# Householder tridiagonalisation written out step by step, its reflectors multiplied out afterwards, with the layer normalisation interleaved by count

### What is the reference?

```python
h = jnp.maximum(_layernorm(x, axis=-1), 0.0)          # x: (128, 120, 1024)
degv = A.sum(axis=0) + A.sum(axis=1) - jnp.diagonal(A)
Ln = dinv[:, None] * (jnp.diag(degv) - A) * dinv[None, :]     # dinv = degv ** -0.5
_, U = jnp.linalg.eigh(Ln)                            # (120, 120)
agg = jnp.einsum('vn,bvd->bnd', U, features)
out = jax.nn.relu(agg @ W1 + b1) @ W2 + b2            # W1: (1024, 128), W2: (128, 1024)
...
f_div_C = jax.nn.softmax(f, axis=-1)
...
z = w_y + x
return jnp.einsum('nv,bvd->bnd', U, z) + z            # and x + that
```

### What does the change do?

The steps are written out for TensorE, VectorE and GpSimd instead of looping, so that every address is a constant and step k works on columns k to 119 only. The gathered transformation is no longer updated in every step: the reflectors are stored as columns and multiplied out once, over 19 small turns, through a triangular factor that is inverted by doubling in seven levels. The sign and shift of a reflector move from VectorE to GpSimd, and the next column is formed from PSUM ahead of the update of the matrix. TensorE's share of the normalisation is cut into pieces, six per sample, of which 3.9 are placed per step, and the rest after the product that opens the eigenvalue search; the grid count stands ahead of sample 91. The power of the layer norm is taken for 64 samples at a time, and its factor is applied when the main stage fetches a sample.

```diff
+            def shift(k):
+
+                pool.wait_ge(u_ready, k + 1)
+                chain(pool.tensor_scalar(sc[:, SGN:SGN + 1], u[:, 1:2], 0.0, 2.0, ALU.is_ge, ALU.mult))
+                chain(pool.tensor_scalar(sc[:, SGN:SGN + 1], sc[:, SGN:SGN + 1], -1.0, None, ALU.add))
+                pool.wait_ge(s2_ready, k + 1)
+                chain(pool.tensor_tensor(sc[:, ROOT:ROOT + 1], sc[:, S2:S2 + 1], sc[:, 11:12], ALU.pow))
+                pool.tensor_tensor(sc[:, DU:DU + 1], sc[:, SGN:SGN + 1], sc[:, ROOT:ROOT + 1], ALU.mult).then_inc(du_ready, 1)
+                pool.tensor_scalar(sc[:, GATE:GATE + 1], sc[:, XN:XN + 1], TINY, -1.0, ALU.is_gt, ALU.mult).then_inc(gate_ready, 1)
+
+            for k in range(STEPS):
+                shift(k)
...
+            def rstds(a, z):
+
+                pool.wait_ge(sq_done, z)
+                chain(pool.tensor_scalar(rstd[0:N, a:z], rstd[0:N, a:z], 1.0 / D, LN_EPS, ALU.mult, ALU.add))
+                pool.tensor_tensor(rstd[0:N, a:z], rstd[0:N, a:z], colA[:, 10:11].to_broadcast([N, z - a]),
+                                   ALU.pow).then_inc(rstd_done, 1)
+            rstds(0, B // 2)
...
-                pool.tensor_copy(pst[0:NO, par, :], P1[0:NO, bass.ds(b * H, H)]).then_inc(pst_sb, 1)
+                pool.tensor_tensor(pst[0:NO, par, :], P1[0:NO, bass.ds(b * H, H)],
+                                   rstd[0:NO, bass.ds(b, 1)].to_broadcast([NO, H]), ALU.mult).then_inc(pst_sb, 1)
...
-            rounds(act, 4, STEPS, slot)
-            for k in range(STEPS, B + 4):
+            rounds(act, 4, WY_SLOT, slot)
+            for k in range(WY_SLOT, B + 4):
                 slot(k, k % 2)
+                if k < WY_SLOT + WY_STEPS:
+                    factor(k - WY_SLOT)
...
+            def norm_piece(i):
+
+
+                t, j = i // 6, i % 6
+                if j < 2 and t < B:
+                    transposes(t, j)
+                if j >= 2 and 0 <= t - 2 < B:
+                    product(t - 2, j - 2)
+
+            def reflect(k, placed, wanted):
+                L = N - k
+                par = k % 2
+                cu = cs[:, par, N - k:2 * N - k]
+                pe.wait_ge(a_ready, k + 1)
+                mm(ps_row[:, k:N], ident[0:N, k + 1:k + 2], QA[:, k:N], start=True, stop=True).then_inc(row_ready, 1)
+                pe.wait_ge(xcol_ready, k + 1)
+                mm(ps_y[:, k:N], xcol[:, par:par + 1], QA[:, k:N], start=True, stop=True).then_inc(y_ready, 1)
+                behind = max(placed, wanted - LN_BEHIND)
+                for i in range(placed, behind):
+                    norm_piece(i)
+                pe.wait_ge(w_ready, k + 1)
+                mm(ps_up[0:N, k:N], cu, zw[:, k:N], start=True, stop=False)
+                mm(ps_up[0:N, k:N], zw[:, :], cu[:, k:N], start=False, stop=True).then_inc(up_ready, 1)
+                mm(ps_V[0:N, 128 + k:129 + k], cu, ones[0:1, 0:1], start=True, stop=True).then_inc(c_kept, 1)
+                for i in range(behind, wanted):
+                    norm_piece(i)
 
             pe.wait_ge(params, 16 * PARAMS)
-            for k in range(4):
-                slot(k, k % 2)
-            rounds(pe, 4, STEPS, slot)
-            for k in range(STEPS, B + 3):
-                slot(k, k % 2)
+            done = 0
+            for k in range(STEPS):
+                wanted = max(0, (k - LN_LEAD) * LN_RATE[0] // LN_RATE[1])
+                reflect(k, done, wanted)
+                done = wanted
...
+                elif i < 16:
+                    level, late_half = (i - 2) // 2, (i - 2) % 2
+                    x = wyX if level else ident[:, :]
+                    y = wyY if level else ident[:, :]
+                    if not late_half:
+                        pe.wait_ge(wy_mask, level + 1)
+                        pe.wait_ge(wy_sb, WY_G + 1 + 3 * level)
+                        mm(ps_V[:, 0:128], wyL, x, start=True, stop=True).then_inc(wy_ps, 1)
+                    else:
+                        pe.wait_ge(wy_sb, WY_G + 2 + 3 * level)
+                        mm(ps_V[:, 128:256], ident[:, :], x, start=True, stop=False)
+                        mm(ps_V[:, 128:256], y, wyP, start=False, stop=True)
+                        mm(ps_V[:, 256:384], ident[:, :], y, start=True, stop=False)
+                        mm(ps_V[:, 256:384], wyP, y, start=False, stop=True).then_inc(wy_ps, 1)
...
+            for i in range(done, (B + 2) * 6):
+                if i % 6 == 0 and 0 <= i // 6 - WY_SLOT - 1 < WY_STEPS - 1:
+                    factor(i // 6 - WY_SLOT - 1)
+                if i == GRID_AT * 6:
+                    pe.wait_ge(grid_below, 1)
+                    mm(ps_up[0:N, 0:1], MJ[:, :], ones[:, 0:1], start=True, stop=True).then_inc(grid_count, 1)
+                norm_piece(i)
...
-            mm(ps_up[0:N, 0:N], QA[:, 0:N], VT[:, :], start=True, stop=True)
-            mm(ps_up[0:N, N:2 * N], VT[:, :], QA[:, 0:N], start=True, stop=True).then_inc(pe_out, 1)
+            mm(ps_up[0:N, 0:N], QA[:, N:2 * N], VT[:, :], start=True, stop=True)
+            mm(ps_up[0:N, N:2 * N], VT[:, :], QA[:, N:2 * N], start=True, stop=True).then_inc(pe_out, 1)
...
+            def norm(size):
+
+
+                need(did(dve.tensor_tensor_reduce(sqj[:, 0:size - 2], u[:, 2:size], u[:, 2:size], 1.0, TINY, ALU.mult,
+                                                  ALU.add, s_(XN))))
                 STT(out=s_(S2), in0=u[:, 1:2], scalar=u[:, 1:2], in1=s_(XN), op0=ALU.mult, op1=ALU.add).then_inc(s2_ready, 1)
-                mark(TS(s_(GATE), s_(XN), TINY, -1.0, ALU.is_gt, ALU.mult))
-                mark(TS(s_(GATE2), s_(XN), TINY, -2.0, ALU.is_gt, ALU.mult))
-                mark(TS(s_(M2), u[:, 1:2], 0.0, 2.0, ALU.is_ge, ALU.mult))
-
-            step(dve.tensor_copy(u[:, 1:N], QA[0:1, N + 1:2 * N]))
-            row_rest(row_norm())
-            lead = n[0]
-
-            def reflect(k, par):
-                n[0] = 0
-                base[0] = (k * PER) + lead
-                dve.wait_ge(rows_ready, k + 1)
-                i_row = did(dve.tensor_copy(row1[:, 0:2 * N], ps_row))
-                dve.wait_ge(root_ready, k + 1)
-                need(0)
-
-                i_du = did(STT(out=s_(DU), in0=s_(M2), scalar=-1.0, in1=s_(ROOT), op0=ALU.add, op1=ALU.mult))
-                need(i_du)
+
+            dve.tensor_copy(u[:, 1:N], QA[0:1, 1:N]).then_inc(u_ready, 1)
+            dve.wait_ge(u_ready, 1)
+            norm(N)
+
+            def reflect(k):
+                L = N - k
+                par = k % 2
+                cu = cs[:, par, N:2 * N]
+                dve.wait_ge(row_ready, k + 1)
+                i_row = did(dve.tensor_copy(row1[:, k:N], ps_row[:, k:N]))
+                dve.wait_ge(du_ready, k + 1)
                 i_u = did(T(u[:, 1:2], s_(DU), u[:, 1:2], ALU.add))
                 dve.wait_ge(y_ready, k + 1)
                 need(i_row)
-
-                i_z = did(STT(out=zw[:, 0:2 * N], in0=row1[:, 0:2 * N], scalar=s_(DU), in1=ps_y, op0=ALU.mult, op1=ALU.add))
+                i_z = did(STT(out=zw[:, k:N], in0=row1[:, k:N], scalar=s_(DU), in1=ps_y[:, k:N], op0=ALU.mult, op1=ALU.add))
                 need(i_u)
-                i_uu = did(STT(out=s_(UU), in0=u[:, 1:2], scalar=u[:, 1:2], in1=s_(XN), op0=ALU.mult, op1=ALU.add))
+                i_uu = did(STT(out=srow[:, k:k + 1], in0=u[:, 1:2], scalar=u[:, 1:2], in1=s_(XN), op0=ALU.mult, op1=ALU.add))
                 need(i_z)
-                i_dot = did(STT(out=sqj[:, 0:N], in0=u[:, :], scalar=1.0, in1=zw[:, bass.ds(k + N, N)], op0=ALU.mult,
-                                op1=ALU.mult, accum_out=s_(AC)))
+                i_dot = did(STT(out=sqj[:, 0:L], in0=u[:, 0:L], scalar=1.0, in1=zw[:, k:N], op0=ALU.mult, op1=ALU.mult,
+                                accum_out=s_(AC)))
                 need(i_uu)
-                i_rec = did(dve.reciprocal(s_(REC), s_(UU)))
+                i_rec = did(dve.reciprocal(s_(REC), srow[:, k:k + 1]))
+                dve.wait_ge(gate_ready, k + 1)
                 need(i_rec)
-                i_ac = did(TS(s_(AC), s_(AC), s_(REC), s_(GATE), ALU.mult, ALU.mult))
-                i_cu = did(TS(cu[:, bass.ds(k, N)], u[:, :], s_(REC), s_(GATE2), ALU.mult, ALU.mult))
+                i_rg = did(T(s_(RG), s_(REC), s_(GATE), ALU.mult))
+                need(i_rg)
+                i_ac = did(T(s_(AC), s_(AC), s_(RG), ALU.mult))
+                late(dve, c_kept, k - 1)
+                i_cu = did(TS(cu[:, 0:L], u[:, 0:L], s_(RG), 2.0, ALU.mult, ALU.mult))
                 need(i_ac)
-                STT(out=zw[:, bass.ds(k + N, N)], in0=u[:, :], scalar=s_(AC), in1=zw[:, bass.ds(k + N, N)],
-                    op0=ALU.mult, op1=ALU.add).then_inc(zw_ready, 1)
-                need(i_cu)
-
-                dve.wait_ge(zw_ready, k + 1)
-                i_n = did(STT(out=rown[:, 1:N], in0=zw[:, bass.ds(k + N + 2, N - 1)], scalar=cu[:, bass.ds(k + 1, 1)],
```

(127 more changed lines are left out.)

150 lines of the change are left out of this document (65 added, 85 removed).

### What did one profiled run look like?

One profiled execution on the slowest core, in us unless ns is written; L12 is line 12 of the kernel. 1 busy time (PEld: TensorE's weight loads), 2 busy tenths in 40 slices (PEclk: granted clock), 3 DMA queues, 4 the chain that ended last, 5 costly groups with the idle time before them and its releaser, 6 DMA issues.

```text
span 3560.7 us, 69190 instructions
## 1 busy us (share of the span) xinstructions
PE 3253.1 (91%) x16195; PEld 2560.6 (72%) x16195; DVE 2433.3 (68%) x6489; ACT 2420.8 (68%) x4353; POOL 1940.0 (54%) x2075
## 2 busy tenths in 40 slices
PE   6999998101999999999999999999999999999997
PEld 4777777100777777777777777777777777777775
DVE  6888885798666666666666666666666666666664
ACT  6999999100667666676676666667667667666775
POOL 3333332000566666666666666666666666666665
PEclk9999999655999999999999999999999999999998
DMA  3343343000122222222222222222222222222222
GB/s 94 104 105 102 103 105 105 12 0 1 51 76 69 73 70 76 73 67 78 72 67 77 68 72 72 73 73 68 77 73 67 78 68 71 73 73 73 68 77 67
DMA packets 111521, 255.54 MB, mean 72 GB/s; under 512 B 47500, under 2 KB 49797, under 8 KB 111493
## 3 DMA queue, kind: packets, MB, share of 16 engines
q1 hardware_dynamic: 111493, 255.25, 26.2%
HBM read 190.69 MB, written 63.44 MB: 71 GB/s over the span
## 4 chain that ended last, share of the span: by engine, by line
PE 75%; issue 12%; DVE 7%; POOL 5%; POOLq 1%; ACT 1%; DMA 0%; ACTq 0%; DVEq 0%; SPq 0%
PE ps_M L673 8%; PE ps_M L675 8%; PE ps_M L674 8%; PE ps_S L750 7%; PE ps_E L673 7%; PE ps_O L673 7%; PE ps_E L674 7%; PE ps_O L675 7%; PE ps_E L675 7%; PE ps_O L674 7%; PE ps_M L734 3%; POOL sc L439 2%; DVE ST L980 1%; POOL rstd L424 1%; PE ps_S L755 1%
## 5 line engine op out<-in xcount | busy, mean ns | idle before, releaser
L464 POOL TENSOR_TENSOR p_lo<-p,p_hi 128x512 fp32r<-128x512 f32 x1024 | 1387.4, 1355 | 942.0 <-ACT p_hi L584 940.2
L579 ACT ACTIVATE p<-ps_E 128x512 f32<-128x512 f32 x1024 | 614.2, 600 | 331.9 <-PE ps_E L675 307.0
L1228 DVE TENSOR_REDUCE nmx<-ps_S 128x1 f32<-128x512 f32 x1024 | 658.0, 684 | 127.1 <-PE ps_S L750 125.1
L584 ACT ACTIVATE p_hi<-p 128x512 fp32r<-128x512 f32 x1024 | 647.0, 632 | 32.6
L673 PE MATMUL ps_E<-o_hi,Q_hi 123*128 123x512 f32 x1024 | 426.9, 417 | 0.0
L673 PE MATMUL ps_O<-p_hi,v_hi 128*121 128x512 f32 x1024 | 406.7, 397 | 4.0 <-POOL p_lo L464 4.0
L675 PE MATMUL ps_O<-p_lo,v_hi 128*121 128x512 f32 x1024 | 406.4, 397 | 0.0
L674 PE MATMUL ps_O<-p_hi,v_lo 128*121 128x512 f32 x1024 | 404.5, 395 | 0.0
L674 PE MATMUL ps_E<-o_hi,Q_lo 123*128 123x512 f32 x1024 | 404.4, 395 | 0.0
L675 PE MATMUL ps_E<-o_lo,Q_hi 123*128 123x512 f32 x1024 | 403.8, 394 | 0.0
L1208 DVE TENSOR_REDUCE gf<-ps_M 128x256 f32<-128x512 f32 x256 | 177.1, 692 | 262.7 <-PE ps_M L675 262.7
(11 more groups left out here) (314 smaller groups left out, 6331.7 us busy)
## 6 DMA issues: line engine op xcount, KB each, us to landing
rbc<-r_dram SPq DMA_DIRECT2D x128, 484.0 KB
xin<-in_x_dram SPq DMA_DIRECT2D x128, 480.0 KB, 4.2
xt<-in_x_dram SPq DMA_DIRECT2D x128, 480.0 KB, 5.0
out_dram<-y SPq DMA_DIRECT2D x128, 480.0 KB, 3.7
o_hi<-mrow SPq DMA_DIRECT2D x256, 2.0 KB
dcol<-y SPq DMA_DIRECT2D x128, 4.0 KB, 2.0
r_dram<-rcol SPq DMA_DIRECT2D x128, 4.0 KB, 1.4
W1s<-in_L_gnn_W_dram SPq DMA_DIRECT2D x1, 512.0 KB, 4.2
```

The source lines that it names most:

```text
L464: pool.tensor_tensor(p_lo[:, c % 4, :], p[:, c % 4, :], p_hi[:, c % 4, :].bitcast(F32), ALU.subtract).then_inc(plo_sb, 1)
L579: act.activation(p[:, c % 4, :], ps_E[c % 2][:, :], ACT.Exp).then_inc(p_sb, 1)
L584: act.activation(p_hi[:, c % 4, :], p[:, c % 4, :], ACT.Copy).then_inc(phi_sb, 1)
L1228: dve.tensor_reduce(nmx[:, c:c + 1], ps_S[SBANK[c]][:, :], AX.X, ALU.max, negate=True).then_inc(max_sb, 1)
```

### How long did it take before?

| | |
|---|---|
| Time, median of 3 | 3561.37 us (3560.35 to 3562.79) |
| Profiled execution, its time and its span | 3562.9 us, 3560.7 us |
| First product of a step starts, last step's work on VectorE ends | 22.20 us, 588.96 us |
| VectorE goes on with the eigenvalues (line 938) | 639.37 us |
| Input of the grid count on TensorE (line 1024) complete | 695.8 us |
| TensorE transposes the eigenvectors (line 661), first product of the main stage | 867.42 us, 875.00 us |
| Window 100 to 574 us: busy of PE, DVE, ACT, POOL | 466.2, 385.9, 447.2, 157.9 us |
| TensorE's granted clock: 100 to 574, 560 to 700, 700 to 1000 us | 1.00, 0.78, 0.68 |

### What was predicted before the run?

Prediction: 118 steps bound by VectorE's chain with a GpSimd trip, nearly at ScalarE's pace, then a TensorE-bound main stage. 85 + 50 - 17 - 8 = 110 us less, so 3452 us, 8 times in 10 between 3420 and 3495 us.

### Faster or slower?

Change in run time: -4.3%.

| | before | after |
|---|---|---|
| Time, median | 3561.19 us (3560.35 to 3562.79) | 3407.47 us (3402.98 to 3414.81) |
| Ratio | | 0.9572 (95%: 0.956 to 0.9584) |
| Profiled execution: time, span | 3562.9, 3560.7 us | 3414.81, 3412.6 us |
| Step 0's last row operation starts (VectorE) | 25.33 us | 23.10 us |
| Mean period of the 118 steps | 4.79 us | 3.92 us |

The change took 153.7 us off, against a forecast of 109. The profiled execution is the slowest of the four, and its span is 148.1 us shorter. That splits as follows: 2.2 us at the start, 104.0 in the steps (563.6 us from 25.33 to 588.96, 459.6 us after), 49.7 in the wait behind them (50.4, now 0.8), 9.5 us lost in the search (228.1 to 237.6), 0.2 lost in the setup of the main stage and 1.9 won in the main stage itself, which nothing in the change explains.

What follows compares the result with a forecast made beforehand.

Steps and rivals of the forecast that it cites:

- The wait behind the steps goes: Behind the 118 steps: VectorE's wait of 50.4 us for ten left-over samples on TensorE disappears, 50 us less.
- A step falls to 4.05 us: In the 118 steps: each goes from 4.80 us to an estimated 4.05 us, about 85 us less.
- The forecast's own 478 us: The 118 steps: their estimated total at 4.05 us each.
- constant addresses: In each step: about 0.1 us less at several links of VectorE's dependent chain.
- Halving the width: In each step: half the mean width takes some 0.06 us from each of eight links.
- Moving sign and shift to GpSimd: In each step: costs back about 0.2 us.
- ScalarE stops pacing: In the steps: ScalarE does 0.65 of a sample per step, 2.85 us, so it no longer sets the pace.
- That nothing else would come of the lower rate: In the steps: fewer samples per step only free ScalarE; the sum has no term for TensorE's clock.
- 5.5 us a step: Slower case: TensorE's pieces wait for ScalarE or code fetch lags; about 3620 us; slower by over 0.2% given 0.04.
- 17 us given back to the samples beside the search: Eigenvalue search: 53 samples and 19 factor turns take some 245 us, normalisation ends last, 17 of the 50 us lost.
- 8 at its end: End of the search: GpSimd's power over 64 columns may add a few us; the sum subtracts 8 us.
- The main stage is left as it was: Main stage, behind the first 875 us: bound by TensorE and nearly unchanged, as GpSimd has slack there.

### Why was the prediction right in direction and too small?

The main cause of the measured gain of 153.7 us (3561.19 to 3407.47 us) is in two parts. The 118 steps went from 4.79 to 3.92 us each, 104 us in all, since they now work on one matrix of shrinking width instead of a pair 240 columns wide, at a rate of samples that ScalarE can keep beside them. And the left-over samples moved behind the product that opens the eigenvalue search, into time that TensorE and ScalarE had spent waiting for VectorE; with that order alone changed in the kernel before, the time fell by 48.2 us, from 3564.09 to 3515.86 us.

The forecast was 110 us, 38 less than the 148.1 us between the profiled executions: 19 of the 38 lie in the steps, 15 in what was to be given back in the eigenvalue search, and 4 at the start and in the main stage, for which it had no term.

**The wait behind the steps goes, 50 us: right.** VectorE's wait for the product that opens the search was 50.4 us and is 0.8 us.

**A step falls to 4.05 us, 85 us in all: the term that was mis-sized, by 19 us.** The measured mean is 3.92 us and 104 us. (The forecast's own 478 us stood for 89 less, not 85, so part of the miss was arithmetic.) Its parts fared differently, and that their sum came near is partly luck: constant addresses gave 0.4 us a step less than the sum needs, and the transformation, which it left out, gave 0.33 us.
- Constant addresses were to give about 0.1 us at several links; 4.80 less 4.05, less 0.48 for the width and plus 0.2 for GpSimd, leaves 0.47 us for them. With the steps of the kernel before merely written out, the mean went from 4.79 to 4.73 us and the time from 3564.1 to 3556.1 us: 0.07 us for the whole step. Two links of VectorE's chain did fall, from 0.50 to 0.36 us and from 0.57 to 0.43, but the step did not follow, as the path over TensorE was as long: it had eight transposes of a sample between the update and the next row product, which started 0.47 us after the matrix was ready and 2.15 us after VectorE's row update, with the loop and without. What constant addresses are worth in the new step, which has no such wait for whole samples, no run shows.
- Leaving the gathered transformation out of the step was not a term of the sum at all. It is a large one: with this work, which the result needs, left out of the written-out steps, and nothing else changed, the mean went from 4.73 to 4.40 us and the time from 0.9978 to 0.9875 of the kernel before, 37 us less. The forecast counted only the halving of 120 columns to 60, not the 240 to 120 ahead of it.
- Halving the width was put at 0.06 us for each of eight links, 0.48 us. With the kernel after held at 120 columns, its steps take 4.25 us at TensorE's full clock, and the shrinking ones 4.07 us at 100 columns and 3.38 us at the end, about 0.5 us less in the mean; with the slow stretches the means are 4.52 and 3.92 us. This part was right. By the Trainium skill, page "VectorE: DVE Perf Modes", section "The TRN2 errata", a VectorE operation pays a fixed cost per instruction beside its elements; the trace agrees, as the row update takes 0.33 us at 120 columns and 0.20 us at 3. So narrowing pays about 1 ns per column and link, and the rest stays.
- Moving sign and shift to GpSimd was put at 0.2 us of loss. No run isolates it. In the trace of the kernel after, VectorE waits for the shift in 41 of 118 steps, 10.9 us in all or 0.09 us per step, behind waits of 53.7 us for TensorE's row product.

The means of the five kernels, from one trace each, add up: 4.79 to 4.73 (8 us over 117 periods), to 4.40 without the transformation (38 us), to 4.52 for the new step at full width, order and count (13 us back), to 3.92 with shrinking widths (70 us), 103 us in all. The 13 us are the clock's: at the full clock the new step takes 4.25 us at full width, less than the 4.38 us at which one sample per step held the old one, but its slow periods add 32 us, some 3 of them at the start. So these are the worths of the parts in this order of changes, and each of the last two holds some of the clock in it.

**ScalarE stops pacing at 0.65 of a sample per step: right, and needed.** In the kernel after ScalarE is busy for 297.9 of 400 us. With the transformation left out but one sample per step kept, ScalarE was busy for 400.00 of 400 us and the steps stood at 4.38 us, whatever else was saved. At 0.92 of a sample in the kernel after, ScalarE was busy for 397.5 of 400 us, the steps took 4.01 us, and the gain was no larger: 3420.8 us (ratio 0.9592, against 0.9572 for the change, with intervals that overlap).

**That nothing else would come of the lower rate: missed.** The forecast had no term for TensorE's clock. At one sample per step the granted clock was 1.00; in the kernel after it is 0.93 over the steps. Behind the first nine, 20 periods are longer, nearly all of them in stretches at the lower clock, and they cost about 15 us in the profiled execution. They are also the likeliest source of the wider spread of the times (3403 to 3415 us, against 3417 to 3422 at the higher rate, where the clock stayed at 1.00): the fastest execution had a mean clock of 0.990, the slowest 0.985. Placed carelessly it is worse: whole samples, two in three steps, in the steps of the kernel before written out, gave a clock of 0.82, 5.41 us per step and 3588.5 us, slower than the kernel before. That is near the 5.5 us a step that the forecast named for pieces that hold up TensorE's order; in the kernel after no such thing came.

**17 us given back to the samples beside the search and 8 at its end, to GpSimd's power over 64 columns: mis-sized, 9.7 of the 25 us came.** The grid count delayed VectorE by 9.3 us, forecast 10, and the search took 237.6 us, forecast 238. But the normalisation was to end last, 245 us behind the steps. Its last product was copied out at 716.3 us, 234 us behind, and VectorE's path, done at 721.0, stayed the later one. The 19 turns of the factor cost ScalarE about 0.3 us each (4.28 us per sample without them, 4.5 to 4.6 with them), half of the forecast. GpSimd's power over 64 columns took 10.5 us, up to 726.6 us, and VectorE's last setup ended at 728.15: it cost nothing, by 1.5 us. The 8 us had no measurement behind them. On GpSimd's timeline in the kernel after, the first fetch of the main stage waits for VectorE:

```profile
716.07 10.54 POOL L463 TENSOR_TENSOR rstd<-rstd,colA 120x64 f32<-120x64 f32 x1
728.29 0.76 POOL L482 TENSOR_TENSOR pst<-P,rstd 121x128 f32<-121x128 f32 x2 [1.68 <-DVE phf L1274]
```

**The main stage is left as it was: right**, 2685.7 and 2683.8 us from its first product to the end of the span. The rest of the gap is the start, where steps began 2.2 us earlier.

Taken together, the measured gain in the profiled execution is 104.0 + 49.7 + 2.2 + 1.9 - 9.5 - 0.2 = 148.1 us, against 85 + 50 - 17 - 8 = 110. The range ended at 3420 us, 12.5 us above the measured time.

### What carries over to other kernels?

When two pieces of work share engines in a fixed ratio per turn, look for the one that has spare time later, and place it by count so that each stage's limit is met: here 0.65 of a sample beside each step, the rest beside the eigenvalue search. Check an in-order queue for what stands ahead of the operation that releases another engine; two moved lines gave 48 us. And before crediting the loop with the gaps between small operations, count every column that the change takes out of them, and see whether the filling work also kept TensorE's clock up.

### What did the runs show of the hardware that was not expected?

- Less work between dependent steps went with a lower clock. From 60 to 460 us, with TensorE shown busy for 98% of the time (393.4 us, before), the granted clock was 1.00, and so it was at 97% in the kernel with 5.5 pieces per step and at 93% (370.2 us, transformation left out); in the kernel after, 88%, it was 0.93, at full width, 85%, 0.89, and with whole samples in two of three steps, 85%, 0.82. The lower shares flatter, as products take longer at the lower clock: from 424 to 433 us, at the full clock, the kernel after has 83%. The clock takes two levels, 1.00, which is 2.4 GHz, and 0.50, 1.2 GHz; the window from 433 to 441 us, most of it at the lower one, has 0.57 in the mean. It fell although TensorE had no long gap: in the three steps ahead of that stretch it waited for VectorE's row for 0.35, 0.32 and 0.85 us, and its longest idle time from 60 to 460 us was 1.0 us. Longest idle times were 0.15 us in the kernel before and 1.9 us with whole samples in two of three steps. Whether the share or the gaps decide, these runs do not separate. By the Trainium skill, page "TensorE: Matmul & The Clock Gate", Part 1, the array is throttled by default and its activity releases it; the trace agrees, as eight transposes near the start of the kernel after, at 48.73 us, took 1.86 us and later ones, at 429.80 us, 1.04 us.
- The lower clock reaches VectorE's chain through TensorE's order: the step ahead of that stretch took 3.44 us and the first one in it 4.65, with four pieces of a sample in each.
- GpSimd's power takes 0.56 us on one column and 10.54 us on 64, 0.16 us for each further column. Gathering 64 powers into one saves less than the number of instructions suggests, but it took the layer norm's power out of the steps.
- Writing 118 steps out in code did not starve any engine: the instruction queues moved 0.38 and 0.66 MB (0.16 and 0.13 before), and at full width and full clock the steps lie within 0.02 us of each other.
